# One kernel change on Trainium2: the up-projection of the sixteen half-size steps as one plain fp32 product instead of a high and low split

## The edit

In the 16 small steps DVE copies the expert's `w0` and `w1` (128x512) into a new tile `w32`, ACT copies the transposed tokens into a new tile `x32`, and PE makes four plain fp32 matmuls of 128 columns, one per chunk. ACT's rounding of the weights and the two DVE subtractions are gone from these steps. The full steps keep the split, with their semaphore counts shifted by 16.

```diff
+        w32, x32 = sb("w32", [P, 2, 2 * HIDDEN]), sb("x32", [P, 2, P])
...
+        w_copied = sem("w_copied")
...
             def pair_step(s, expert):                     # ACT
-                if s < STEPS:
+                if HALVES <= s < STEPS:
                     a.copy(wup_hi[:, s % 2, :], w01[:, bass.ds(expert, 1), :, :].rearrange("p o a m -> p (o a m)")
                            ).then_inc(whi_done, 1)
                     act.wait_ge(xT_pe, s + 1)
-                    a.copy(xT_hi[:, s % 2, 0:tiles_of(s), :], xTP[:, 0:tiles_of(s), :]).then_inc(xhi_done, 1)
+                    a.copy(xT_hi[:, s % 2, :, :], xTP).then_inc(xhi_done, 1)
+                elif s < HALVES:
+                    act.wait_ge(xT_pe, s + 1)
+                    a.copy(x32[:, s % 2, :], xTP[:, 0, :]).then_inc(xhi_done, 1)
...
             def pair_step(s, expert):                     # DVE
-                if s < STEPS:
-                    dve.wait_ge(whi_done, s + 1)
+                if s < HALVES:
+                    v.tensor_copy(w32[:, s % 2, :], w01[:, bass.ds(expert, 1), :, :]
+                                  .rearrange("p o a m -> p (o a m)")).then_inc(w_copied, 1)
+                elif s < STEPS:
+                    dve.wait_ge(whi_done, s - HALVES + 1)
                     v.tensor_tensor(wup_lo[:, s % 2, :], w01[:, bass.ds(expert, 1), :, :]
                                     .rearrange("p o a m -> p (o a m)"), wup_hi[:, s % 2, :].bitcast(F32), ALU.subtract)
                     dve.wait_ge(xhi_done, s + 1)
...
             def pair_step(s, expert):                     # PE
-                if 1 <= s <= STEPS:
-                    pe.wait_ge(xT_done, s)
+                if 1 <= s <= HALVES:
+                    pe.wait_ge(xhi_done, s)
+                    pe.wait_ge(w_copied, s)
+                elif 1 <= s <= STEPS:
+                    pe.wait_ge(xT_done, s - HALVES)
...
                 if 1 <= s <= STEPS:
-                    k, n = (s - 1) % 2, tiles_of(s - 1)
-                    for c in range(4):
-                        chunk = slice(c * P, (c + 1) * P)
-                        for j, (wp, xp) in enumerate(((wup_hi, xT_hi), (wup_hi, xT_lo), (wup_lo, xT_hi))):
-                            ins = t_.matmul(upP[k][:, c // 2, c % 2 * PAIR:(c % 2 + 1) * PAIR], wp[:, k, chunk],
-                                            xp[:, k, 0:n, :].to_broadcast([P, 2, P]) if n == 1 else
-                                            xp[:, k, :, :].rearrange("p h n -> p (h n)"), start=(j == 0), stop=(j == 2))
+                    k = (s - 1) % 2
+                    if s <= HALVES:
+                        for c in range(4):
+                            ins = t_.matmul(upP[k][:, c // 2, c % 2 * PAIR:c % 2 * PAIR + P],
+                                            w32[:, k, c * P:(c + 1) * P], x32[:, k, :],
+                                            start=True, stop=True)
+                    else:
+                        ...
```

More of the change, by code:

```diff
@@ L1005, in pair_step @@
                     dve.wait_ge(xhi_done, s + 1)
-                    tiles = slice(0, tiles_of(s))
-                    v.tensor_tensor(xT_lo[:, s % 2, tiles, :], xTP[:, tiles, :], xT_hi[:, s % 2, tiles, :].bitcast(F32),
-                                    ALU.subtract).then_inc(xT_done, 1)
+                    v.tensor_tensor(xT_lo[:, s % 2, :, :], xTP, xT_hi[:, s % 2, :, :].bitcast(F32), ALU.subtract
+                                    ).then_inc(xT_done, 1)
                 if 1 <= s <= STEPS:
@@ L1216, in pair_step @@
                 if 1 <= s <= STEPS:
-                    k, n = (s - 1) % 2, tiles_of(s - 1)
-                    for c in range(4):
-                        chunk = slice(c * P, (c + 1) * P)
-                        for j, (wp, xp) in enumerate(((wup_hi, xT_hi), (wup_hi, xT_lo), (wup_lo, xT_hi))):
-                            ins = t_.matmul(upP[k][:, c // 2, c % 2 * PAIR:(c % 2 + 1) * PAIR], wp[:, k, chunk],
-                                            xp[:, k, 0:n, :].to_broadcast([P, 2, P]) if n == 1 else
-                                            xp[:, k, :, :].rearrange("p h n -> p (h n)"), start=(j == 0), stop=(j == 2))
+                    k = (s - 1) % 2
[5 more added lines that the diff above has]
+                    else:
+                        for c in range(4):
+                            chunk = slice(c * P, (c + 1) * P)
+                            for j, (wp, xp) in enumerate(((wup_hi, xT_hi), (wup_hi, xT_lo), (wup_lo, xT_hi))):
+                                ins = t_.matmul(upP[k][:, c // 2, c % 2 * PAIR:(c % 2 + 1) * PAIR], wp[:, k, chunk],
+                                                xp[:, k, :, :].rearrange("p h n -> p (h n)"), start=(j == 0), stop=(j == 2))
                     ins.then_inc(up_done, 1)
```

## What the kernel has to compute

```python
# x is the image batch plus its convolution block
t = _to_tokens(x)                       # (16, 784, 128)
u = _ln_t(t)                            # norm over the 128 channels
top_vals, top_idx = jax.lax.top_k(u @ wg, 2)
top_w = jax.nn.softmax(top_vals, axis=-1)
dense_w = jnp.sum(jax.nn.one_hot(top_idx, 16) * top_w[..., None], axis=-2)
out = 0
for e in range(16):                     # w0, w1: 128 x 256; wo: 256 x 128
    h = jax.nn.silu(u @ w0[e]) * (u @ w1[e])
    out = out + dense_w[..., e:e + 1] * (h @ wo[e])
x = _from_tokens(t + out, x)
```

## Baseline

| what | value |
|---|---|
| median of 3 runs | 620.5 us (620.47 to 620.95) |
| profiled execution, its own time | 617.97 us |
| its span | 616.2 us |
| PE busy | 552.2 us (90%) |
| DVE busy | 458.2 us (74%) |
| ACT busy | 374.4 us (61%) |
| POOL busy | 415.0 us (67%) |
| L1221, three groups, 456 matmuls each | 303, 283 and 282 ns of one |
| L497 POOL scatter of results, x212 | 215.4 us, 1016 ns of one |
| L1003 DVE low part of the weights, 128x512, x114 | 79.0 us, 693 ns of one |
| L624 ACT high part of the weights, 128x512, x114 | 70.0 us, 614 ns of one |

### Profiler output for the unedited kernel

How to read it: one execution, slowest core, us unless ns; L and a number is a source line. 1 busy time by engine, 2 the same in 40 slices (tenths; PEclk the granted TensorE clock), 3 DMA queues, 4 the chain that set the end, 5 groups by cost and what they waited for, 6 DMA issues and landing times.

```text
span 616.2 us, 12550 instructions
## 1 busy us (share of the span) xinstructions
PE 552.2 (90%) x3877; PEld 467.1 (76%) x3877; DVE 458.2 (74%) x1364; ACT 374.4 (61%) x1036; POOL 415.0 (67%) x433
## 2 busy tenths in 40 slices
PE   7999999999999998533999999999999999999923
PEld 5666666666666665221899999999999999999922
DVE  3479999999999998857566666677777777777624
ACT  2256666666666664441567777777777777777710
POOL 4006777777777777777644677777777777777750
PEclk8999999999999998765999999999999999999975
DMA  8879411111111111116422333555555555555538
GB/s 170 203 211 350 127 53 53 52 52 52 52 52 52 52 52 53 52 52 123 113 71 66 92 104 104 156 155 171 177 171 180 160 178 158 171 167 183 159 114 287
DMA packets 54420, 77.00 MB, mean 125 GB/s; under 512 B 13152, under 2 KB 38624, under 8 KB 54368
## 3 DMA queue, kind: packets, MB, share of 16 engines
q1 hardware_dynamic: 37616, 48.74, 28.0%
q0 software_dynamic: 13056, 26.97, 13.2%
q10 hardware_dynamic: 3696, 0.64, 0.8%
HBM read 39.75 MB, written 36.56 MB: 124 GB/s over the span
## 4 chain that ended last, share of the span: by engine, by line
PE 65%; DVE 14%; ACT 7%; issue 6%; POOL 3%; DMA 3%; SPq 1%; DVEq 0%; POOLq 0%; ACTq 0%
PE pair L1221 26%; PE pair L1230 15%; PE pair L1083 7%; PE pair L1107 4%; PE pair L1214 4%; ACT sq L555 3%; DVE acc_x L760 3%; PE pair L1092 3%; PE pair L1061 2%; POOL sent L482 2%; ACT hs L544 2%; DVE pair L736 2%; PE pair L1071 2%; ACT hs L539 2%; POOL result L497 1%
## 5 line engine op out<-in xcount | busy, mean ns | idle before, releaser
L497 POOL DMA_INDIRECT result<-hs,acc_x x212 | 215.4, 1016 | 79.9 <-issue 53.5
L482 POOL DMA_INDIRECT sent<-rows,slot x192 | 188.4, 981 | 87.2 <-issue 56.1
L1221 PE MATMUL pair<-xT_hi,wup_hi 128*128 128x256 f32 x456 | 138.1, 303 | 0.0
L1012 DVE TENSOR_TENSOR acc_x<-xpad,pair 128x512 f32<-128x512 f32 (+1 forms) x114 | 74.1, 650 | 79.8 <-ACT xpad L641 79.2
L1221 PE MATMUL pair<-xT_hi,wup_lo 128*128 128x256 f32 x456 | 129.1, 283 | 0.0
L1221 PE MATMUL pair<-xT_lo,wup_hi 128*128 128x256 f32 x456 | 128.8, 282 | 0.0
L1083 PE MATMUL pair<-xpad,tap_diag 128*128 128x392 f32 x320 | 113.6, 502 | 6.0 <-ACT hs L539 6.0
L1230 PE MATMUL pair<-wo_sb,acc_x 128*128 x848 | 112.8, 274 | 0.6 <-DVE acc_x L1012 0.6
L1230 PEld LDWEIGHTS pair<-wo_sb,acc_x 128*128 128x128 f32 x848 | 104.5, 191 | 0.8 <-issue 0.8
L1083 PEld LDWEIGHTS pair<-xpad,tap_diag 128*128 128x128 f32 x320 | 60.0, 191 | 56.1 <-DVE xpad L720 9.6
L641 ACT ACTIVATE xpad<-pair 128x512 f32<-128x512 f32 (+1 forms) x114 | 64.7, 567 | 61.8 <-PE pair L1221 61.8
(11 more groups left out here) (206 smaller groups left out, 743.0 us busy)
## 6 DMA issues: line engine op xcount, KB each, us to landing
acc_x<-sent SPq DMA_DIRECT2D x98, 130.0 KB, 2.1
rows<-result SPq DMA_DIRECT2D x28, 384.0 KB
xres<-in_x SPq DMA_DIRECT2D x16, 392.0 KB, 3.9
out_x<-xres SPq DMA_DIRECT2D x13, 384.0 KB
w<-in_L_ffn_w SPq DMA_DIRECT2D x2, 2048.0 KB, 13.5
result<-hs,acc_x POOLq DMA_INDIRECT x212
sent<-rows,slot POOLq DMA_INDIRECT x192, 2.3
sent<-padrow SPq DMA_DIRECT2D x1, 2080.0 KB, 13.6
```

Of the source, the lines that this page charges most:

```text
L482: g.indirect_dma_start(out=sent, out_offset=bass.IndirectOffsetOnAxis(ap=to[:, t, c:c + 1], axis=0), in_=from_[:, t, c, :], in_offset=None ...
L497: g.indirect_dma_start(out=result, out_offset=bass.IndirectOffsetOnAxis(ap=xd[:, u, h, P + 1:P + 2].bitcast(I32), axis=0), in_=yb[:, u, h, ...
L1012: v.tensor_tensor(hidden(hh[:, t % 2, :], width), hidden(sg[:, t % 2, :], width), hidden(upP[t % 2][:, 1, :], width), ALU.mult).then_inc(h ...
L1221: ins = t_.matmul(upP[k][:, c // 2, c % 2 * PAIR:(c % 2 + 1) * PAIR], wp[:, k, chunk], xp[:, k, 0:n, :].to_broadcast([P, 2, P]) if n == 1 else
```

## Expected

Small steps would fall from PE's 1.99 us to 1.2, after which POOL's scatters bound the expert stage; POOL's 13 to 15 us, less one or two at the changeover, gave 13.5 us off: 607.0 us, range 603.5 to 612.0.

## Measured

Faster: a run takes 1.3% less time than it did.

The changed kernel takes 612.4 us (611.9 to 614.6, 4 runs) against 620.7 us before, a ratio of 0.987 with a 95% interval of 0.985 to 0.989: 8.3 us faster. The prediction was 607.0 us with a range of 603.5 to 612.0, so the direction was right, the size was not, and the time lies 0.4 us outside the range.

The account below looks back on a forecast made before the run.

Parts of the forecast that it names:

- The step that failed: Small steps: the four new matmuls priced like the down-projection's at 0.44 us, so PE would need 0.99 us a step.
- its end of the scatters near 582 us: End of the expert stage: POOL, fed faster than it works, ends its last scatter near 582 us, against 596.8 before.
- the 13.5 forecast: Whole kernel: expected gain of 13.5 us, from POOL's 13 to 15 us, less one or two at the changeover.
- PE sets the pace of the small steps: Small steps before the change: PE's matmuls and transpose take 1.99 us in all and set the pace.
- The loop through ACT and DVE at 1.2 us: Small steps: copy, scaling, silu and product between up- and down-projection hold a step at 1.2 us, at most 1.4.
- the 0.69 taken as the worst: Small steps: DVE's weight copy may cost the 0.69 us of the subtraction it replaces, making a step at most 1.4.
- POOL starved in the small steps, and ends the stage: Expert stage: POOL's scatters set the end; POOL starved about 15 us before, and stays busy from 302 us after.
- the 11 that the prediction put into the small steps: Small steps before the change: some 11 of the about 15 us for which POOL is starved.
- 302.65 + 279 = 581.7: POOL's result scatters: first start at 302.65 us, then 279 us for all 212 at mean 1.02 with 0.30 between.
- the prediction had set aside one or two: Where small steps give way to full ones: one or two us taken off POOL's gain of 13 to 15 us.
- The rival of the prediction: Full steps: unfilled PE gets a lower clock; a tenth at half clock adds some 25 us, about 632; slower 0.03.

## Looking back

### Why the direction was right and the size was not

**The step that failed: four plain fp32 matmuls of 128 columns were put at 0.44 us; they take 0.89.** The 0.44 was read from the group of four that is the down-projection of a small step. That group is two matmuls of the source, not four: each plain fp32 matmul is two records of 0.111 us on PE. The line's total of before already said so, with 848 records for 2 x 16 + 4 x 98 = 424 matmuls. An fp32r matmul is one record (0.119 us for 256 columns), and so is a transpose. With PE at 1.45 us a step and not 1.0, the 1.2 us that the prediction put as the step could not be reached. This one term accounts for most of the missing 5 us: with two of the four chunks left out, which gives the small steps the 0.44 us, a step took 1.17 us and the kernel 607.8 us, where the prediction had said 607.0. That the two agree so closely is in part luck. The forecast was added up from a profiled execution of the kernel before that was 2.5 us faster than any timed one, and its end of the scatters near 582 us was not reached even so (586.5 us). Between profiled executions the kernel with two of the four chunks gained 9.9 us and not the 13.5 forecast.

**The main cause of the 8.3 us** is the length of the sixteen small steps on PE: 1.99 us before (1.43 for twelve fp32r matmuls, 0.11 and 0.45 for the rest), 1.45 after (0.89 for the eight records of four plain fp32 matmuls). 16 x 0.54 = 8.6 us against 8.3 measured, interval 6.6 to 9.5. Between the profiles of the two kernels the whole stretch of small steps is 8.0 us shorter. Steps of other lengths lie on the same line; the last two columns are 16 times the difference to 1.99, and the measured difference to the kernel before in the same comparison, each uncertain by 1 to 1.5 us:

| kernel | small step, us | by 16 steps, us | measured, us |
|---|---|---|---|
| changed, two of the four chunks multiplied twice (twelve records) | 1.90 | -1.4 | -2.5 |
| before, with eight of the twelve fp32r matmuls | 1.71 | -4.5 | -4.9 |
| changed | 1.45 | -8.6 | -8.3 |
| changed, with two of the four chunks | 1.17 | -13.1 | -12.8 |

**PE sets the pace of the small steps.** That was right, and it still holds after the change: the chain of waits runs through PE from 302 to 318 us, but for 0.04 us.

**The loop through ACT and DVE at 1.2 us.** The prediction let the copies, the silu and the product between an up-projection and its down-projection hold a step at 1.2 us. Right as a bound (1.17 us measured once PE had only 1.0 us of work), but it did not bind, as PE's own 1.45 us is longer. DVE's copy of the weights cost 0.42 us, well under the 0.69 taken as the worst. What the prediction did not say is that this bound is itself a product of the change: with the casts and subtractions kept and only PE's work cut, the steps stopped at 1.71 us and the kernel at 615.8. ACT's and DVE's relief is worth little or nothing alone (618.2 us with PE at 1.90 us a step, 1.1 us more than PE's steps account for and within the interval), but without it some 3 of the 8 us would be missing, as an estimate from the 615.8.

**POOL starved in the small steps, and ends the stage.** The first half was right: POOL's idle time before its result scatters fell by 10.5 us, close to the 11 that the prediction put into the small steps. That it would stay busy from 302 us on and end near 582 was wrong; its last scatter ended at 590.3. The 8.6 us beyond the 302.65 + 279 = 581.7 that it had reckoned are these: the first result scatter started 1.3 us later, as POOL was still busy with the last scatters of the convolution stage; the 212 scatters with their gaps came to 280.5 us, not 279; and POOL was still starved for 5.8 us. Of these, 3.4 us lie where small steps give way to full ones, for which the prediction had set aside one or two. The later start is seen without the change too: with eight scatters added to the kernel before, its first result scatter started at 305.15 us. That POOL is close behind PE is shown by eight more scatters of a tile in the small steps: nothing in the kernel before, 5 us in the changed one.

**No lower clock.** The rival of the prediction, a PE no longer filled and granted a lower clock, did not come. From the changed kernel's windows (width, then busy us of PE, PEld, DVE, ACT and POOL, granted clock, DMA share, GB/s):

```profile
298.00:322.00 24.00, 23.57 (x207) 22.88 (x206) 12.61 (x32) 15.11 (x48) 18.02 (x19) 1.00 0.44 114
322.00:590.00 268.00, 259.38 (x2236) 258.23 (x2235) 184.57 (x331) 196.35 (x489) 203.33 (x199) 0.99 0.48 151
```

PE stayed busy for 23.57 of 24 us in the small steps, and the clock was granted at 1.00, its level of 2.4 GHz. In the full steps it was 0.99 of that, the only lower slice being the last 30 us (0.95), where PE runs out of work at 582 us.

**The small loss at the seam.** Where the small steps end, the weights and tokens of the first full step must be split: ACT casts the weights behind the silu of a small step, and DVE's two subtractions follow. PE waits for them. The chain of waits of the changed kernel:

```profile
319.30 0.38 ACT xpad L647
...
319.99 0.63 ACT wup_hi L627
...
320.75 0.69 DVE wup_lo L1012
321.44 0.35 DVE xT_lo L1015
321.78 0.04 issue
321.83 0.44 PE pair L1225 x2
```

PE's last small down-projection starts at 320.88 us and takes 0.45, so about 0.5 us is lost here. From the end of an up-projection at 319.27 us the split takes until 321.8, 2.5 us, and PE has 0.45 + 0.22 + 0.89 + 0.45 = 2.0 us of work meanwhile; with the 1.43 us of before it would by this estimate have had 2.55, and the chain of the kernel before shows no such wait. This was not tried alone.

### What to carry to other kernels

Before a matmul is priced by a row of the same type and shape, count the records against the matmuls of the source: here a plain fp32 matmul of 128 columns is two records, 0.22 us, and one of fp32r with 256 columns is one, 0.12 us, so three of the latter per chunk against one of the former save 0.14 us and not 0.25. The split that feeds its columns twice to reach 256 still loses here to the plain product, as the tile has only 128 of them. And when the pacing engine is relieved, look at the next ones at once. ACT and DVE set a floor to a step here, 1.71 us with the split kept and 1.17 with plain copies, and only what lies above the floor is gained. POOL limits the stage as a whole: its 212 scatters with their gaps need 280 us, and 5 of the 10.2 us that were added to them in the changed kernel came out as time.

### What the runs showed that was not expected

- A plain fp32 matmul appears as two records of 0.111 us each with its own weight load (128 matmul records and as many weight loads for 64 matmuls on L1231), while a transpose of the same type and shape appears as one.
- DVE copies 128x512 fp32 in 0.42 us, where the subtraction with two inputs of that size takes 0.69.
- POOL's indirect scatter of 128 rows mostly takes 0.97 us, at times 1.1 to 1.6 (mean 1.02), and the next follows after 0.30 when its data are ready; eight more of them cost a kernel 5 us or nothing, by whether POOL had slack in that stretch.
